# Gating block of a two-layer gated cross-attention and expert network: one weight split moved on TensorE, copies reordered on ScalarE, waits of VectorE merged

## What was changed

On ScalarE the f16 copy of a group (`xs_g`) goes behind the two copies of the transposed rows and behind the copy of the logits of the group before. On TensorE the difference of the fourth W2 piece goes ahead of the one-hot products. On VectorE `link` takes several instructions and waits once for all of them; the two steps on `tmp` that need only the scan and the counts go beside the shift and the conversion of the tile counts.

```diff
--- before.py
+++ after.py
@@ -994,15 +994,15 @@
                         nc.scalar.copy(logits_T[:, par], banks[0:E, 3 + par, :]).then_inc(s_lc, 1)
 
                     def step(g, par, h):
-                        act.wait_ge(s_xn, GT * g + GT)
-                        wait(act, s_st[par], 16 * h)
-                        nc.scalar.copy(xs_g[:, par, :, 0, :], xn_g[:, par]).then_inc(s_xh, 1)
                         for pair in range(2):
                             act.wait_ge(s_tx, 2 * g + (pair + 1))
                             wait(act, s_lt, g - 1)
                             nc.scalar.copy(xT_g[:, par, pair], pGX[:, pair]).then_inc(s_tc, 1)
                         if g > 0:
                             logits_copy(g - 1, 1 - par)
+                        act.wait_ge(s_xn, GT * g + GT)
+                        wait(act, s_st[par], 16 * h)
+                        nc.scalar.copy(xs_g[:, par, :, 0, :], xn_g[:, par]).then_inc(s_xh, 1)
                     for g in range(NG):
                         step(g, g % 2, g // 2)
                     logits_copy(NG - 1, 1)
@@ -1064,8 +1064,8 @@
                     sel = sel16.rearrange("p t e -> p (t e)")
                     nc.tensor.matmul(banks[:, 3, 0:NCOL], tri, sel, start=True, stop=True).then_inc(s_pf, 1)
                     nc.tensor.matmul(banks[:, 4, 0:NCOL], ones16, sel, start=True, stop=True).then_inc(s_pf, 1)
-                    w2_difference(pe, 1)
-                    w2_difference(pe, 2)
+                    for q in range(1, W2_BEFORE):
+                        w2_difference(pe, q)
 
                     def hot(g, par):
                         pe.wait_ge(s_hot, 2 * g + 2)
@@ -1077,7 +1077,6 @@
                         last.then_inc(s_hm, 1)
                     for g in range(NG):
                         hot(g, g % 2)
-                    w2_difference(pe, W2_BEFORE - 1)
 
                 @block.vector
                 def _(dve):
@@ -1109,10 +1108,11 @@
 
                     count = [0]
 
-                    def link(instruction):
-
-                        count[0] += 1
-                        instruction.then_inc(s_r, 1)
+                    def link(*instructions):
+
+                        for instruction in instructions:
+                            count[0] += 1
+                            instruction.then_inc(s_r, 1)
                         dve.wait_ge(s_r, count[0])
 
                     def bt(v):
@@ -1140,27 +1140,26 @@
 
                     dve.wait_ge(s_pf, 2)
                     dve.wait_ge(s_gc, 9)
-                    for e in range(E):
-                        link(nc.vector.tensor_tensor_scan(incl[:, e, :], ones_t, pTot[:, :, e], 0.0, ALU.mult, ALU.add))
+                    link(*[nc.vector.tensor_tensor_scan(incl[:, e, :], ones_t, pTot[:, :, e], 0.0, ALU.mult, ALU.add)
+                           for e in range(E)])
                     link(nc.vector.tensor_scalar(tiles_i[:, 0, :], incl[:, :, T - 1], 1.0, float(TT - 1), ALU.max, ALU.add))
-                    link(nc.vector.tensor_scalar(tiles_i[:, 1, :], tiles_i[:, 0, :], TT.bit_length() - 1, None, ALU.arith_shift_right))
-                    link(nc.vector.tensor_copy(tiles_f[:, 0, :], tiles_i[:, 1, :]))
+                    link(nc.vector.tensor_scalar(tiles_i[:, 1, :], tiles_i[:, 0, :], TT.bit_length() - 1, None, ALU.arith_shift_right),
+                         nc.vector.tensor_tensor(tmp, incl.rearrange("p e t -> p t e"), pTot, ALU.subtract))
+                    link(nc.vector.tensor_copy(tiles_f[:, 0, :], tiles_i[:, 1, :]),
+                         nc.vector.tensor_tensor(tmp, tmp, pPre, ALU.add))
                     link(nc.vector.tensor_tensor_scan(tiles_f[:, 1, :], ones_t[:, 0:E], tiles_f[:, 0, :], 0.0, ALU.mult, ALU.add))
                     link(nc.vector.tensor_tensor(tiles_f[:, 2, :], tiles_f[:, 1, :], tiles_f[:, 0, :], ALU.subtract))
                     link(nc.vector.tensor_scalar(tiles_f[:, 2, :], tiles_f[:, 2, :], float(TT), None, ALU.mult))
-                    link(nc.vector.tensor_tensor(tmp, incl.rearrange("p e t -> p t e"), pTot, ALU.subtract))
-                    link(nc.vector.tensor_tensor(tmp, tmp, pPre, ALU.add))
                     link(nc.vector.tensor_tensor(tmp, tmp, be(tiles_f[:, 2, :]), ALU.add))
-                    for k in range(2):
-                        link(nc.vector.tensor_tensor(oh[k], oh[k], tmp, ALU.mult))
-                        link(nc.vector.tensor_reduce(pos_f[:, k, :], oh[k], AX, ALU.add))
+                    link(*[nc.vector.tensor_tensor(oh[k], oh[k], tmp, ALU.mult) for k in range(2)])
+                    link(*[nc.vector.tensor_reduce(pos_f[:, k, :], oh[k], AX, ALU.add) for k in range(2)])
                     link(nc.vector.tensor_copy(pos[:], pos_f))
                     flat = pos[:].rearrange("p a b -> p (a b)")
-                    link(nc.vector.tensor_scalar(lohi_i[:, 0, :], flat, P - 1, None, ALU.bitwise_and))
-                    link(nc.vector.tensor_scalar(lohi_i[:, 1, :], flat, P.bit_length() - 1, None, ALU.arith_shift_right))
-                    for part in range(2):
-                        link(nc.vector.tensor_copy(lohi[:, part].rearrange("p g k j -> p k g j"),
-                                                   lohi_i[:, part, :].rearrange("p (k g j) -> p k g j", k=2, j=GT)))
+                    link(nc.vector.tensor_scalar(lohi_i[:, 0, :], flat, P - 1, None, ALU.bitwise_and),
+                         nc.vector.tensor_scalar(lohi_i[:, 1, :], flat, P.bit_length() - 1, None, ALU.arith_shift_right))
+                    link(*[nc.vector.tensor_copy(lohi[:, part].rearrange("p g k j -> p k g j"),
+                                                 lohi_i[:, part, :].rearrange("p (k g j) -> p k g j", k=2, j=GT))
+                           for part in range(2)])
 
 
                     def hot(g, par, h):
```

## What the kernel has to compute

```python
x = x + tanh(g_xattn[0]) * L0_xattn(layernorm(x), ctx_1024, ...)
x = x + tanh(g_ffn[0]) * L0_ffn(layernorm(x), Wg, bg, W1, b1, W2, b2)
x = x + tanh(g_xattn[1]) * L1_xattn(layernorm(x), ctx_1024, ...)
x = x + tanh(g_ffn[1]) * L1_ffn(layernorm(x), ...)

def L0_ffn(x, Wg, bg, W1, b1, W2, b2):          # 8 experts, top 2
    probs = softmax(x @ Wg + bg)
    topk_probs, topk_idx = top_k(probs, 2)
    topk_probs = topk_probs / sum(topk_probs)
    weights = one_hot(topk_idx) * topk_probs     # per token and expert
    h = gelu(x @ W1[e] + b1[e])
    return sum_e weights[e] * (h @ W2[e] + b2[e])
```

## The kernel as it stood

| What | us |
| --- | --- |
| median of three runs | 1244.98 |
| the profiled execution's own time | 1244.24 |
| its span in the trace | 1242.5 |
| first and last group's transposes start on TensorE (L1028) | 271.20 and 303.30 |
| last logits product transposed back (L1051) starts | 309.77 |
| first matmul of the expert block (L1270) | 355.03 |
| busy: TensorE, VectorE, ScalarE, GpSimd | 1127.6, 865.1, 700.0, 553.0 |

### Its profile

The page is one execution under the profiler, slowest core; times in us unless marked ns, Lnnn a source line. Parts: engine busy times, 40 slices in busy tenths (PEclk is TensorE's granted clock), DMA queues, the critical chain, the costliest instruction groups (busy, mean ns, idle before and its releaser), DMA issues. The chain is left out here.

```text
span 1242.5 us, 28912 instructions
## 1 busy us (share of the span) xinstructions
PE 1127.6 (91%) x8636; PEld 894.8 (72%) x8637; DVE 865.1 (70%) x1721; ACT 700.0 (56%) x2303; POOL 553.0 (45%) x637
## 2 busy tenths in 40 slices
PE   6699999968769999999999999986999999976997
PEld 4478888845458888888888887883777777753443
DVE  4799999966836645555455553456788888867996
ACT  2499999925234433333333332346788888755774
POOL 4677777755032222222222221046899999630100
PEclk9799999979779999999999999998999999989999
DMA  5250000035333342222222333021111111000112
GB/s 175 73 174 27 1 1 1 1 112 195 102 94 87 91 106 75 73 76 74 74 76 76 76 76 104 19 72 34 31 31 34 35 34 35 9 1 1 35 34 68
DMA packets 93529, 77.50 MB, mean 62 GB/s; under 512 B 49108, under 2 KB 84048, under 8 KB 93329
## 3 DMA queue, kind: packets, MB, share of 16 engines
q1 hardware_dynamic: 86641, 57.93, 16.0%
q0 software_dynamic: 6816, 18.62, 5.5%
HBM read 47.69 MB, written 18.61 MB: 53 GB/s over the span
## 5 line engine op out<-in xcount | busy, mean ns | idle before, releaser
L1337 ACT ACTIVATE work<-banks,b_cols 128x256 f32<-128x256 f32 x312 | 130.8, 470 | 275.5 <-PE banks L1270 274.7
L578 ACT ACTIVATE work<-banks,nmax 128x77 f32<-128x77 f32 x1024 | 272.0, 384 | 0.6 <-issue 0.2
L697 PE MATMUL banks<-region_b,work 128*128 128x256 f16 x1920 | 222.4, 274 | 3.3 <-DVE x_res L513 3.3
L1289 PE MATMUL banks<-region_b,work 128*128 x1872 | 223.5, 273 | 0.0
L697 PEld LDWEIGHTS banks<-region_b,work 128*128 128x128 f16 x1920 | 189.0, 98 | 26.1 <-DVE work L501 2.9
L1353 DVE CAST work<-work 128x512 f16<-128x512 f32 x156 | 71.8, 460 | 183.7 <-ACT work L1337 183.4
L1289 PEld LDWEIGHTS banks<-region_b,work 128*128 128x128 f16 x1872 | 181.5, 98 | 23.4 <-issue 0.2
L631 POOL TENSOR_TENSOR work<-work,srec 128x1232 f32<-128x1232 f32 x64 | 143.8, 2247 | 41.1 <-DVE srec L530 24.5
L478 DVE TENSOR_REDUCE smax<-banks 128x6 f32<-128x462 f32 (+1 forms) x192 | 108.8, 579 | 45.9 <-PE banks L662 43.7
L1245 POOL COPY idx_ring<-slot_token 128x2 int32<-128x2 int32 x39 | 8.3, 213 | 295.8 <-issue 239.1
L578 ACT ACTIVATION_READ_ACCUMULATOR work<-banks,nmax 128x1 f32 x512 | 132.2, 259 | 0.0
(11 more groups left out here) (228 smaller groups left out, 1796.6 us busy)
## 6 DMA issues: line engine op xcount, KB each, us to landing
ys<-work SPq DMA_DIRECT2D x39, 256.0 KB, 2.3
region_a<-in_L_ffn_W SPq DMA_DIRECT2D x31, 256.0 KB, 2.8
region_b<-in_L_ffn_W SPq DMA_DIRECT2D x7, 1024.0 KB, 8.0
x_res<-in_x SPq DMA_DIRECT2D x4, 1024.0 KB, 11.2
xs<-region_b SPq DMA_DIRECT2D x8, 512.0 KB, 3.5
out<-x_res SPq DMA_DIRECT2D x8, 512.0 KB, 2.9
wkv_early<-in_L_xattn_w_kv SPq DMA_DIRECT2D x6, 256.0 KB, 3.8
work<-xs,idx_ring POOLq DMA_INDIRECT x78, 3.2
```

The source lines that it names most:

```text
L578: nc.scalar.activation(S[:, par, h * SK:(h + 1) * SK], pS[:, b, at:at + SK], ACT.Exp, bias=nmax[:, par, h:h + 1], scale=softmax_scale, **s ...
L697: last = nc.tensor.matmul(pO, PT[:, par, pp, j, :], VW[:, pv, b2, j, :], start=(n == 0), stop=(n == 3 * J - 1))
L1289: last = nc.tensor.matmul(pY[:, s, :], hh[:, b, ph, k, s * P:(s + 1) * P], wB[:, bass.ds(e, 1), o:o + D].rearrange("p a m -> p (a m)"), st ...
L1337: nc.scalar.activation(hf[:, b % 2, k * TT:(k + 1) * TT], banks[:, b, k * TT:(k + 1) * TT], ACT.Gelu, bias=b1f[:, bass.ds(e * FC + (2 * b ...
```

## On the chip

New time over old: 1.0083, so slower.

The changed kernel takes 1257.22 us, the median of seven runs (1254.09 to 1260.24), beside 1246.88 us (1244.01 to 1250.28) for the kernel before: the ratio is 1.0083, with a 95% interval of 1.0065 to 1.0101. It is slower by about 10 us where 2 us less was forecast.

A forecast was written before the change was run, and what follows sets the result against it. The prediction took the time at which the barrier falls as what counts: -4.4 us (end of block), -1.0 us (merged waits) and +3.3 us (ScalarE's order) sum to about -2 us, 1243.0 us, range 1240.0 to 1246.5 us.

The forecast's parts named there:

- The end of the block: Before the barrier: the moved fourth weight split fits TensorE's idle time, VectorE's chain sets the end, about 4.4 us less.
- The merged waits: VectorE's steps on the path to the barrier: thirteen waits go, each worth 0.03 to 0.1 us, about 1 us less.
- The new loop: Eight groups: f16 copy some 4.5 us later, two groups take about 10.4 us, last transposes start about 3.3 us later.
- strongest way to a slower kernel: Groups: GpSimd's low halves stretch VectorE's normalisation, about 12 us per pair, groups end 8 to 9 us late, 1248 us.
- Behind the barrier: After the block: everything starts relative to the barrier, so only when the barrier falls counts; no separate loss or gain.

## Afterwards

### Why the prediction was wrong

The main cause of the measured outcome is the new order on ScalarE. With the f16 copy put back in front and all else of the change kept, the kernel took 1237.47 us beside 1247.39 us before; with the new order alone, 1260.49 us. With the f16 copy moved only so far that it stands ahead of the logits copy, the changed kernel took 1242.36 us. The f16 copy of a group stands behind the logits copy of the group before, which waits for a matmul product; the normalisation two groups later waits for the f16 copy, for GpSimd's subtraction behind it and for the reciprocal root behind that; and TensorE waits for the normalisation. The eight groups took 43.81 us instead of 32.10 us by this loop, and the way from the last one to the first routing step 11.72 us instead of 7.54 us.

Point by point:

- **The end of the block: right.** The prediction said that the fourth weight split fits in TensorE's idle time ahead of the one-hot products, delays the first of them by little and frees the barrier about 4.4 us earlier. With the old order on ScalarE, the stretch from the first one-hot step to the barrier went from 19.08 to 15.05 us, 4.0 us less. VectorE waited 0.55 us instead of 0.21 for the first products, so they were delayed by some 0.3 us.
- **The merged waits: right in kind, too small.** The prediction gave about 1 us for thirteen waits, at 0.03 to 0.1 us each. The stretch from the first routing step to the first one-hot step went from 14.50 to 12.72 us, 1.8 us less, 0.14 us for each wait. The eight scans alone went from 2.00 to 1.00 us for seven waits. The prediction took its lower price from the 0.03 us between two dependent steps and left too little for the overlap of independent ones.
- **The new loop: right mechanism, wrong size; this is the step that failed.** The prediction followed the same loop through copy, subtraction, root and normalisation, took 10.4 us for two groups and came to 3.3 us of loss. Measured were 11.7 us in the groups and 4.2 us behind them, 15.9 us. The place of the f16 copy in the loop was right; the price of a round was not, as two terms were left out of the sum.
- **First missing term: GpSimd inside the normalisation.** The loop was summed with 1.4 us for the normalisation. In the new rhythm the next subtraction of GpSimd can start inside it, 0.6 us after its start, and then it takes 3.20 us. With 100 filler matmuls in TensorE's idle gaps, which kept its clock up, two groups took 12.02 us and the stretch of all groups 40.64 us, 8.5 us more than before. The three stretched normalisations on that kernel's path, 1.8 us each, are 5.4 us; with the predicted 3.3 us that makes 8.7 us. In the changed kernel without filler only two were stretched, those of the fourth and the last group; the sixth group's took 1.38 us, as GpSimd's subtraction (300.16 us) started only at its end. The size of this term is read from the traces; no run took the overlap alone away. The prediction had named this as its strongest way to a slower kernel (12 us for two groups, 1248 us), and gave it too little weight: the kernel before already had three such normalisations, of 3.08 to 3.25 us, in its trace. Its 1248 us holds nothing for the clock. The Trainium skill, page "SBUF — State Buffer", section "Who interferes with whom", has GpSimd and VectorE's operations in a two-port mode, which `tensor_scalar` can enter, exclude each other for a whole instruction. The trace agrees in size: of the 32 normalising instructions of the kernel after, the median takes 406 ns and the longest 2227 ns, 1.8 us more, beside a GpSimd subtraction of 2.12 us. That the normalisation runs in such a mode no run here shows. The view of this line's instructions (shortest, median and longest in ns; first and last start) has it:

```profile
L1100 DVE TENSOR_SCALAR region_b<-x_res,work x32: 400/406/2227, 268.6 to 313.5; 128x256 f32<-128x256 f32 x32
```

- **Second missing term: TensorE's clock.** The prediction took 4.0 us of TensorE's work for every round of the new loop, its price at the high level, though longer idle stretches were what the loop would bring. After 4.28 us without work ahead of the fourth and the last group, the transposes took 1.97 us instead of 1.10, and the fourth group's product 3.58 instead of 1.90, with 0.50 of the clock granted instead of 1.00. The f16 copy waits for that product, so the slow clock goes into the next round of the loop. From the fourth to the sixth group the changed kernel took 13.58 us, with TensorE's work at 7.3 us and the normalisation at 1.38; from the sixth to the last 13.65 us, with TensorE's work at 5.5 us and the normalisation at 3.20. Its rows for the sixth group:

```profile
298.86 1.38 DVE L1100 TENSOR_SCALAR region_b<-x_res,work 128x256 f32<-128x256 f32 x4 [6.95 <-POOL work L972]
...
302.32 3.52 PE L1041 MATMUL banks<-region_b,work 128*8 128x256 f32 x8
```

  With the 100 filler matmuls the groups took 40.64 us instead of 43.81 and the way behind them 7.54 instead of 11.72, so the clock's part in this block is 3.2 + 4.2 = 7.4 us of 15.9. The whole kernel with that filler took 1251.49 us, against 1257.22 us. The rest, 8.5 us, is the chain of waits with GpSimd's part in it. The Trainium skill, page "TensorE: Matmul & The Clock Gate", section "What's actually happening", has TensorE run at half rate after idleness until activity releases it; the trace agrees, with 3.58 us against 1.90 us for the same product.
- **Behind the barrier: not foreseen, and only partly explained.** The prediction moved everything behind the barrier as one piece. It took 902.26 us instead of 898.08 us in the profiled executions, with the same instructions. Of the 4.2 us, 2.8 lie between the barrier and ScalarE's next table load (497.0 us, then 499.8 us) and 1.4 behind that load. Two places where the clock differs are, counted from the barrier, the stretch from 440 to 460 us, and the 20 us from that table load. Before, then after (start and end us; length; busy time and instructions of TensorE, its weight loads, VectorE, ScalarE, GpSimd; granted clock; DMA share; GB/s):

```profile
784.40:804.40 20.00, 18.11 (x101) 15.89 (x100) 10.25 (x17) 9.18 (x13) 1.39 (x2) 1.00 0.00 1
841.40:861.40 20.00, 10.67 (x45) 4.87 (x46) 11.90 (x33) 11.17 (x64) 13.87 (x21) 0.87 0.14 40
```

```profile
793.20:813.20 20.00, 18.11 (x94) 16.23 (x94) 9.30 (x15) 8.39 (x13) 1.39 (x2) 0.91 0.00 1
853.00:873.00 20.00, 12.15 (x42) 5.45 (x43) 11.12 (x33) 9.91 (x55) 12.40 (x19) 0.73 0.11 32
```

  The granted clock is lower in both, 0.91 for 1.00 and 0.73 for 0.87. The kernel with 100 filler matmuls shows 0.91 and 0.72 there and takes 901.73 us behind its barrier. The kernel with the old order on ScalarE shows 1.00 and 0.87 and takes 896.85 us. The kernel before with the new order alone shows 1.00 and 0.73 and takes 900.18 us. So a lower clock goes with these 4 us, at places that no part of the change touches, in the first of them with the same 18.11 us of busy time; that it causes them was not tested. In the seven traces the low value at the second place, 0.72 or 0.73, stands in all four kernels whose f16 copy waits behind the logits copy and in none of the other three. What decides at such a place whether the clock falls was not tried. It also need not be the change: twenty runs of the kernel before spread from 1243.27 us, with a mean granted clock of 0.963, to 1250.59 us, with 0.955.

### What to carry to other kernels

In an engine's in-order queue, look at what the instruction ahead waits for, not at how long it runs: a copy of 0.57 us in front of the f16 copy cost the kernel 15.9 us in this block, since it waits for another engine's product and the copy behind it feeds a two-buffer loop. When a change lengthens such a loop so that the matmul engine idles longer than before (4.28 us here), price its next work at the low clock level too, and look which operations of VectorE and GpSimd the new rhythm lays on each other. Time the parts of a change alone: two of three here save 5.8 us together in the block's trace and 9.9 us by the medians (1237.47 against 1247.39 us), and the third hid it.

### What the runs showed of the hardware

- The length of one idle gap did not settle whether TensorE's clock fell. In the changed kernel with 58 filler matmuls, too few for its gaps, a gap of 2.87 us ahead of the sixth group was followed by the low clock at once (1.83 us for transposes of 1.09 us). A gap of 2.43 us ahead of its last group left the transposes at 1.09 us, but the products behind them took 5.28 us instead of 3.62 us. In the changed kernel a gap of 1.77 us ahead of the sixth group was followed by transposes of 1.09 us and then a product of 3.52 us instead of 1.90, with 0.52 of the clock. In the kernel before a gap of 1.83 us ahead of the seventh group was followed by neither (1.09 and 1.90 us).
- Filler on TensorE cost nothing that the trace shows: 100 matmuls of 256 columns, 11.4 us of busy time in the three gaps, and the kernel became 5.7 us faster than without them (1251.49 against 1257.22 us).
- The stretch from 440 to 460 us behind the same barrier got 1.00 of the clock in four kernels and 0.91 in three. The 20 us from the next table load got 0.87 in three kernels, which took 896.85 to 898.08 us behind the barrier, and 0.72 or 0.73 in four, which took 900.18 to 902.26 us.
- Eight scans of 32 elements took 2.00 us with a wait behind each and 1.00 us with one wait behind all.
